# Five probability buffers, values three units behind the scores, and VectorE's low parts in two halves

### What does this kernel compute?

```python
attn = jnp.einsum('bikgd,bjkd->bkgij', qg, k) * scale
attn = jnp.where(causal, attn, jnp.finfo(dt).min)
p = jax.nn.softmax(attn.astype(jnp.float32), axis=-1).astype(dt)
out = jnp.einsum('bkgij,bjkd->bikgd', p, v).reshape(b, t, H * D)
...
x = x + ga * (out @ Wo)
```

### What was edited?

A fifth buffer for exponentials and low parts is put into the tail of x_t, which is no longer read when attention runs; the exponential of unit u waits for the values of unit u - 5, and values run three units behind the step. The second half of the residual's input, whose place overlaps, is loaded after attention in place of during it. A low part of VectorE is cut in two, 512 columns and the rest (256 and 128 for narrow units), with the first row maximum of that step between; where a step has no maxima, in the last two heads, it stays whole. GpSimd's low parts stay whole.

```diff
-LAG = 2
+LAG = 3
+UR = 5
...
-        p_hi = p32[:, :, :].bitcast(BF16)[:, :, 1:4 * BANK:2]
+        spare = x_t[:, :, :].rearrange("p k t -> p (k t)")[:, 5 * 2 * BANK:8 * 2 * BANK]
+        p32_r = [p32[:, r] for r in range(4)] + [spare[:, 0:4 * BANK].bitcast(F32)]
+        p_lo_r = [p_lo[:, r] for r in range(4)] + [spare[:, 4 * BANK:6 * BANK].bitcast(FP16)]
+        p_hi_r = [p.bitcast(BF16)[:, 1:4 * BANK:2] for p in p32_r]
...
-                load(x_st, x[b].rearrange("(t p) d -> p t d", p=P), ld_xr)
+                load(x_st[:, 0:HT], x[b, 0:HT * P].rearrange("(t p) d -> p t d", p=P), ld_xr[0])
...
                 end_phase(sp, b, 1)
+                load(x_st[:, HT:NT], x[b, HT * P:T].rearrange("(t p) d -> p t d", p=P), ld_xr[1])
...
-                    act.wait_ge(pv_done, b * UT + n * NU + LAST[j] + 5)
+                    act.wait_ge(pv_done, b * UT + n * NU + LAST[j] + UR + 1)
...
-                        if not ON_POOL[u]:
+                        takes = [i for kind, i in ITEMS_AT[u] if kind == "unit"]
+                        if ON_POOL[u]:
+                            for i in takes:
+                                take_maximum(i)
+                        else:
 
                             w = width(UNITS[k][1])
+                            cuts = (0, 2 * P, w) if w < BANK else (0, BANK, w)
                             dve.wait_ge(exp_done, b * UT + u + 3)
-                            dve.tensor_tensor(p_lo[:, u % 4, 0:w], p32[:, u % 4, 0:w], p_hi[:, u % 4, 0:w],
-                                              ALU.subtract).then_inc(lo_dve, 1)
-                        for kind, i in ITEMS_AT[u]:
-                            if kind == "unit":
+                            for a, i in enumerate(takes[0:1] + [None]):
+                                low = dve.tensor_tensor(p_lo_r[u % UR][:, cuts[a]:cuts[a + 1] if takes else w],
+                                                        p32_r[u % UR][:, cuts[a]:cuts[a + 1] if takes else w],
+                                                        p_hi_r[u % UR][:, cuts[a]:cuts[a + 1] if takes else w], ALU.subtract)
+                                if i is not None:
+                                    take_maximum(i)
+                            low.then_inc(lo_dve, 1)
+                            for i in takes[1:]:
                                 take_maximum(i)
...
-            pe.sem_inc(pv_done, 4)
+            pe.sem_inc(pv_done, UR)
```

More of the change, by code:

```diff
@@ L313, in program @@
         ctx.close()
-        ld_c, ld_small, ld_wmod, ld_mu, ld_x, ld_w, ld_xr, ld_parts, st_parts = (
-            sem(n) for n in ("ld_c", "ld_small", "ld_wmod", "ld_mu", "ld_x", "ld_w", "ld_xr", "ld_parts", "st_parts"))
+        ld_c, ld_small, ld_wmod, ld_mu, ld_x, ld_w, ld_parts, st_parts = (
+            sem(n) for n in ("ld_c", "ld_small", "ld_wmod", "ld_mu", "ld_x", "ld_w", "ld_parts", "st_parts"))
+        ld_xr = [sem(f"ld_xr_{r}") for r in range(2)]
         ld_b2, b2_clear, b2_split = sem("ld_b2"), sem("b2_clear"), sem("b2_split")
@@ L666, in attend @@
                             pool.wait_ge(exp_done, b * UT + u + 3)
-                            pool.tensor_tensor(p_lo[:, u % 4, 0:w], p32[:, u % 4, 0:w], p_hi[:, u % 4, 0:w],
+                            pool.tensor_tensor(p_lo_r[u % UR][:, 0:w], p32_r[u % UR][:, 0:w], p_hi_r[u % UR][:, 0:w],
                                                ALU.subtract).then_inc(lo_pool, 1)
@@ L677, in _ @@
                 end_phase(pool, b, 1)
-                pool.wait_ge(ld_xr, (b + 1) * 16)
-                settle(pool)
                 def residual(t):
+                    if t % HT == 0:
+                        pool.wait_ge(ld_xr[t // HT], (b + 1) * 16)
+                        settle(pool)
                     pool.wait_ge(y_done, b * NT + t + 1)
@@ L818, in attend @@
                         act.wait_ge(pv_done, b * UT + u + 1)
-                        act.activation(p32[:, u % 4, 0:w], scores_of(u, w), ACT.Exp, scale=SM_SCALE).then_inc(exp_done, 1)
+                        act.activation(p32_r[u % UR][:, 0:w], scores_of(u, w), ACT.Exp, scale=SM_SCALE).then_inc(exp_done, 1)
                         for kind, i in (ITEMS_AT[u - 1] if u else []):
@@ L1607, in values @@
                         for qt in range(q0 // P, 4):
[L1609 to L1612, removed]
+                            for part in (p_hi_r[u % UR], p_lo_r[u % UR]):
+                                mm = pe.matmul(ps[:, 4, qt * VW:(qt + 1) * VW], part[:, at:at + P], v_stack[:, g, kt, :],
+                                               start=(kt == 0 and qt == 0 and part is p_hi_r[u % UR]),
+                                               stop=(kt == 4 * j + 3 and part is p_lo_r[u % UR]), skip_group_check=True)
                             at += P
```

### What does the profiler show before the change?

The page is one execution under the profiler, slowest core; times in us unless marked ns, Lnnn a source line. Parts: engine busy times, 40 slices in busy tenths (PEclk is TensorE's granted clock), DMA queues, the critical chain, the costliest instruction groups (busy, mean ns, idle before and its releaser), DMA issues.

```text
span 2985.5 us, 57990 instructions
## 1 busy us (share of the span) xinstructions
PE 2483.4 (83%) x20992; PEld 1424.3 (48%) x21016; DVE 1865.8 (62%) x2802; ACT 1278.8 (43%) x1834; POOL 1336.3 (45%) x880
## 2 busy tenths in 40 slices
PE   6578888888735999999966888888874499999998
PEld 3434555555512555554433355555552255555544
DVE  3548999999685333333636789899977633333363
ACT  1131656655625444443212265656562534444321
POOL 0035888888662000004732489888875300000374
PEclk9579999999876999999987999999997599999999
DMA  4222000000010122223432210000001022221343
GB/s 172 95 94 91 14 13 18 7 2 2 5 64 31 65 75 75 74 75 99 150 117 88 75 48 13 13 13 2 2 2 67 13 80 75 75 75 68 93 137 114
DMA packets 110845, 178.32 MB, mean 60 GB/s; under 512 B 15813, under 2 KB 61894, under 8 KB 108774
## 3 DMA queue, kind: packets, MB, share of 16 engines
q1 hardware_dynamic: 110278, 170.38, 17.4%
q10 hardware_dynamic: 288, 4.19, 0.3%
HBM read 109.39 MB, written 65.01 MB: 58 GB/s over the span
## 4 chain that ended last, share of the span: by engine, by line
PE 47%; POOL 25%; issue 15%; DVE 7%; ACT 2%; DMA 1%; DVEq 1%; POOLq 0%; SPq 0%; ACTq 0%
POOL p_lo L667 19%; PE ps L1704 11%; PE ps L1727 11%; PE ps L1768 4%; PE ps L1771 4%; PE ps L1769 4%; PE ps L1717 2%; PE ps L1537 2%; PE ps L1677 1%; PE ps L1474 1%; POOL xf L690 1%; PE ps L1745 1%; PE ps L1546 1%; POOL cos L652 1%; PE ps L1751 1%
## 5 line engine op out<-in xcount | busy, mean ns | idle before, releaser
L667 POOL TENSOR_TENSOR p_lo<-p 128x1024 f16<-128x1024 f32 (+2 forms) x424 | 777.1, 1855 | 172.8 <-ACT p L819 171.2
L819 ACT ACTIVATE p<-ps 128x1024 f32<-128x1024 f32 (+2 forms) x640 | 569.5, 895 | 334.3 <-PE ps L1610 330.9
L1164 DVE TENSOR_REDUCE row_max<-ps 128x1 f32<-128x512 f32 (+2 forms) x1120 | 610.2, 599 | 76.2 <-PE ps L1549 44.8
L727 POOL TENSOR_TENSOR o_th<-o_th,token_max 128x512 f32<-128x512 f32 x128 | 189.2, 1504 | 932.1 <-ACT token_max L964 838.1
L1546 PE MATMUL ps<-k_stack,q_stack 96*128 96x512 f16 (+3 forms) x1280 | 391.9, 358 | 88.9 <-DVE row_max L1164 67.9
L1610 PE MATMUL ps<-v_stack,p 128*128 128x65 f16 x4352 | 365.4, 197 | 48.1 <-POOL p_lo L667 46.9
L1588 PE MATMUL ps<-q_stack,k_stack 97*128 97x512 f16 (+3 forms) x1280 | 373.2, 362 | 35.5 <-ACT p L819 30.2
L1610 PEld LDWEIGHTS ps<-v_stack,p 128*128 128x128 bf16 x4352 | 316.5, 100 | 106.0 <-POOL p_lo L667 65.1
L1610 PE MATMUL ps<-v_stack,p_lo 128*128 128x65 f16 x4352 | 364.0, 197 | 0.0
L1704 PE MATMUL ps<-xn_th,mu_ring 128*128 128x512 f16 x1024 | 327.2, 387 | 11.9 <-ACT o_th L914 7.6
L1186 DVE TENSOR_TENSOR p_lo<-p 128x1024 f16<-128x1024 f32 (+1 forms) x216 | 313.8, 1458 | 29.5 <-ACT p L819 29.5
(11 more groups left out here) (234 smaller groups left out, 4066.2 us busy)
## 6 DMA issues: line engine op xcount, KB each, us to landing
logits_scratch<-l_st SPq DMA_DIRECT2D x64, 512.0 KB, 4.3
o_th<-logits_scratch SPq DMA_DIRECT2D x128, 256.0 KB, 3.0
w_sb<-in_L_ffn_W_dram SPq DMA_DIRECT2D x64, 256.0 KB, 2.8
q_stack<-qk_scratch SPq DMA_DIRECT2D x96, 128.0 KB, 2.8
qk_scratch<-o_tl SPq DMA_DIRECT2D x40, 256.0 KB, 2.2
mu_ring<-mu_scratch SPq DMA_DIRECT2D x32, 256.0 KB, 4.9
x_scratch<-xf SPq DMA_DIRECT2D x32, 256.0 KB, 2.0
xn_th<-x_scratch SPq DMA_DIRECT2D x8, 1024.0 KB, 8.5
```

The costliest lines, as they stand in the source:

```text
L667: pool.tensor_tensor(p_lo[:, u % 4, 0:w], p32[:, u % 4, 0:w], p_hi[:, u % 4, 0:w], ALU.subtract).then_inc(lo_pool, 1)
L819: act.activation(p32[:, u % 4, 0:w], scores_of(u, w), ACT.Exp, scale=SM_SCALE).then_inc(exp_done, 1)
L1164: dve.reduce_max(row_max[:, (w // NA + AHEAD) % 2, i, p:p + 1], ps[:, RING_BANK["unit", w], 0:cols], AX.X).then_inc(a_max, 1)
```

### How fast was the old version?

| | |
|---|---|
| median of three runs | 2985.59 us (2984.69 to 2986.59) |
| profiled execution, its span | 2987.28 us, 2985.5 us |
| busy over the span: TensorE, VectorE | 2483.4 us, 1865.8 us |
| busy over the span: GpSimd, ScalarE | 1336.3 us, 1278.8 us |
| share of the chain that ended last: low parts on GpSimd | 19% |

### What was predicted before the run?

VectorE, nearly full in attention, was taken as the floor. Gains of 35 plus 12, less 12 for added instructions and some 7 for new coupling, gave about 28 us off: 2,958 us, range 2,932 to 2,984.

### Faster or slower?

The edit cost 3.8% of the run time.

The changed kernel took 3095.42 us (median of four runs, 3094.36 to 3100.44) against 2985.14 us (the kernel before, now also of four runs): ratio 1.0375, 95% interval 1.0357 to 1.0393. It is 110 us slower; 2,958 us had been forecast.

The account below looks back on a forecast made before the run.

Parts of the forecast that it names:

- That VectorE is the floor, with some 60 us of idle time in attention: Attention, some 1,050 us: VectorE is busy 93.4 and 94.0 of 100 us; its idle time, some 60 us, about caps any gain.
- That values would wait less for GpSimd's low parts, 35 us of 46.9: Attention: low parts get one more step, about 1.6 us, before values need them; of the 46.9 us wait, 35 should go.
- That a maximum between the halves would let row scores go earlier, 10 to 15 us: Attention: a row maximum passes after about half of 1.59 us; row scores' 67.9 us wait for VectorE shrinks by 10 to 15.
- That 168 more VectorE instructions cost 0.07 us each, 12 us in all: First fourteen heads: one more instruction per VectorE low part, priced by back-to-back maxima; 12 us, part of it in idle time.
- The way to the other side, some 300 ns of fixed cost and 3,000 us: VectorE low parts: some 300 ns fixed cost times 168 is 50 us, ending at about 3,000 us; chance of slower 0.10.
- That the later load of the residual's input hides: Output projection: the later load of half of the residual's input hides behind eight tiles.

### Why was the prediction wrong?

The change made the kernel 110 us slower because VectorE's low parts and GpSimd's low parts exclude each other, and the cut made VectorE ask twice for a unit. VectorE's low parts grew from 315 to 499 us; 173 of those 184 us are time in which a piece stood behind a GpSimd pass in flight. Such waits went from 154 to 243, and from 0.67 to 1.13 us each. With the cut undone and the rest kept the kernel took 2968.2 us, and with the cut alone 3066.6, against 2983.6 of the kernel before, measured beside them. With GpSimd's passes replaced by writes that read nothing, 512-column second halves fell from 1.98 us on average (where a GpSimd pass had begun since the first half) to 0.68.

The Trainium skill's page "SBUF — State Buffer", section "Who interferes with whom", states that a VectorE instruction with two SBUF inputs contends with a GpSimd instruction that reads SBUF, and not with one that only writes it; by its section "Summary: rules for kernel authors" the second one to issue "**fully blocks** until the first finishes". The runs agree: a blocked 512-column piece ended 548 ns (546 to 555) after the GpSimd pass, and beside pure writes none of the second halves was blocked. Those writes are another and shorter operation than the passes (951 ns against 1.89 us), so the runs by themselves don't show that it is the reading that matters.

- **That VectorE is the floor, with some 60 us of idle time in attention.** Right as to the floor, and the cut hurt at once: in two stretches of attention VectorE went from 93 and 94 to 99 and 98 of 100 us, and of its 156 us more of busy time 43 came out of its idle time and 113 lengthened the span. The idle time was sized by those stretches; over the whole of attention in both batches it was 98 us.
- **That values would wait less for GpSimd's low parts, 35 us of 46.9.** The wait itself fell by 33 us, to 14.0, in a kernel that had become slower. With whole low parts, where the buffers and the lag act alone, it fell by 23 us, to 23.5, and the kernel gained 15; meanwhile the row scores waited 24 us longer for maxima, so part of the gain was turned into a wait for the engine that is the floor.
- **That a maximum between the halves would let row scores go earlier, 10 to 15 us.** This failed. The wait of row scores for maxima rose from 67.9 to 177.2 us: a second half that is blocked holds up all maxima behind it. With the same order of instructions and GpSimd only writing, the wait was 34.0 us. With the halves next to each other it was still 160.6, and that is not explained.
- **That 168 more VectorE instructions cost 0.07 us each, 12 us in all.** This is the step that failed most: the sum has no term for the wait of these instructions for GpSimd, and that wait grew by 173 us. The 0.07 us are right where nothing waits: from start to next start two pieces of 512 columns took 0.60 us each, a whole part of 1,024 took 1.13. But the price was taken from maxima that run back to back, and those have one input, in PSUM; those of 512 columns took 677 ns beside GpSimd's passes and 678 beside its pure writes. A low part has two inputs in SBUF. Of the 168 second pieces of the changed kernel 136 took over 1 us.
- **The way to the other side, some 300 ns of fixed cost and 3,000 us.** It had the right engine and, in the main, the wrong mechanism: its 300 ns came from averages in which waits for GpSimd passes stand. Where nothing blocked it a piece took 0.28 us for 128 columns, 0.55 for 384, 0.68 for 512 and 1.22 for 1,024. That leaves about 0.15 us of a piece's duration that doesn't depend on the columns, an estimate from the first three, and half of it overlaps the next instruction. It did name GpSimd's passes "disturbed more often", without a price.
- **That the later load of the residual's input hides.** Right, as far as the residual goes: its 16 tiles took 39.4 us from the end of the first to that of the last in each batch before the change, and 39.3 and 39.7 after. They start 1.7 us later after the last values, and what sets that is not shown.

The trace of the kernel before held the answer: low parts of 1,024 columns on VectorE ranged from 1,210 to 2,890 ns while no maximum took over 693, and an average of 1,589 ns stood for parts of 1.22 us that found GpSimd idle and parts of 1.86 on average that did not. What hid it is that the wait is shown inside the busy time, so the view of waits has no row for it.

### What carries over to other kernels?

Where VectorE and GpSimd both run operations with two SBUF inputs, count how often each has to get in, not only the columns: with 1.89 us passes on the other side, a piece of 0.28 us became 1.81. Before cutting such an operation to let other work through, ask what the other engine will start between the pieces: here GpSimd began a pass between the starts of the two in 108 of 112 pairs of 512-column pieces, and the cut by itself cost 83 us. A wide spread of durations of one form on one engine is the sign to look for; lay its longest instances beside the other engine's timeline.

### What did the runs show that was not expected?

A waiting GpSimd pass gets in even between two VectorE low parts that stand back to back: with the halves adjacent 78 of 168 second pieces took over 1 us, each of them behind a GpSimd pass that had begun during the first piece, and the kernel 3058.3 us against 2968.2 with whole low parts. And a blocked piece is shorter, once free, than one that starts alone: 548 against 680 ns for 512 columns, so some 0.13 us of it passes while it is blocked. The delay goes the other way too: a GpSimd pass of 1,024 columns took 1.89 us undisturbed and 2.27 on average when it began during a VectorE low part of the changed kernel.
